# First feed-forward of a vision tower on one core: every picked expert matrix copied and made the stationary operand, 32 columns at a time

### What does this kernel compute?

```python
last = hidden_states[:, -1, :]
logits = gelu(last @ Wp1 + bp1, approximate=False) @ Wp2 + bp2
sel = argmax(softmax(logits, axis=-1), axis=-1)          # one expert per image
w1 = W1[sel]                                             # (16, 256, 512)
w2 = W2[sel]                                             # (16, 512, 256)
h = gelu(einsum('bsh,bhf->bsf', hidden_states, w1) + b1[sel][:, None, :], approximate=False)
reasoned = einsum('bsf,bfh->bsh', h, w2) + b2[sel][:, None, :]
out = hidden_states + 0.3 * (reasoned @ Wo + bo)
```

### Which lines change?

In the up product the roles are swapped: 32 columns of the picked matrix stand in TensorE, and the 36 tokens of an image stream past them. Four such pieces fill 128 output partitions, so a pair takes 64 matmuls of 36 columns for the up product and 64 for the down product. Outputs now have features on the partitions: GELU writes `hgT` at once, VectorE copies the down product into `rT` at once, and the transposes, their copies, and the ScalarE copy `rr` are gone. Every picked matrix, both images', is copied first. VectorE copies the first image's up and down matrices (and both down matrices of pairs 0 and 1), ScalarE the second image's. The second half's predictor uses Tanh, from which VectorE works out the exponentials, in place of Exp, so ScalarE changes no tables there. The orders of work on TensorE, VectorE and ScalarE in the stage are written anew, and GpSimd zeroes the padding of `hgT` earlier on.

```diff
@@ constants
+COLUMNS = 32
+UP_SETS = 3
+W2_DVE = 2
+        def up_second(p):
+            return q[:, :, 0:FFN] if p % 2 else kqv[:, :, 0:FFN]
+        def down_second(p):
+            flat = hg.rearrange("p b n -> p (b n)") if p % 2 else sc.rearrange("p b n -> p (b n)")
+            return flat[:, 0:FC * EMB].rearrange("p (k n) -> p k n", k=FC)
...
@@ ScalarE
+            def second_matrix(p):
+                act.wait_ge(S["pick_ready"], p // HPAIRS + 1)
+                if p >= 2:
+                    act.wait_ge(S["f1_mm"], p - 1)
+                r = (2 * p + 1) % 8
+                second_expert[p] = act.value_load(pick[r:r + 1, p // HPAIRS, 0:1], min_val=0, max_val=EXP - 1)
+                act.activation(up_second(p), w1a[:, bass.ds(second_expert[p], 1), :, :], ACT.Copy)\
+                   .then_inc(S["w1_second"], 1)
...
+            def down_matrix(p):
+                act.wait_ge(S["f2_mm"], p - 1)
+                act.activation(down_second(p), w2a[:, bass.ds(second_expert[p], 1), :, :], ACT.Copy)\
+                   .then_inc(S["w2_copied"], 1)
...
+            for p in range(PAIRS):
+                hidden_gelu(p)
+                if p >= W2_DVE:
+                    down_matrix(p)
+                if p == 0:
+                    predictor_gelu(1)
                 if p == 1:
-                    predictor_gelu(1)
+                    predictor_tanh(1)
                 if p == 2:
-                    act.preload_act_table_set("natural_log_exp_and_others")
-                    predictor_exp(1)
-                    act.preload_act_table_set("gelu_and_others")
+                    one_hot_columns(1)
+                if p + 2 < PAIRS:
+                    second_matrix(p + 2)
...
@@ VectorE
+            one_hot(0)
             first_matrix(0)
             centre(1, 1, h)
+            first_matrix(1)
+            dve.wait_ge(S["w2a_in"], 32)
+            down_matrix(0, 0)
+            down_matrix(0, 1)
+            scale(1, 1, xn)
+            first_matrix(2)
+            down_matrix(1, 0)
+            down_matrix(1, 1)
+            dve.wait_ge(S["bias_ready"], 1)
+            residual(0)
+            first_matrix(3)
+            predictor_logits(1)
+            predictor_pick(1)
+            one_hot(1)
+            for p in range(PAIRS):
+                reasoned_rows(p)
+                if p + 2 < PAIRS:
+                    down_matrix(p + 2, 0)
+                if p < HPAIRS:
+                    first_matrix(HPAIRS + p)
                 if p == 0:
+                    residual(1)
+                if p == HPAIRS - 1:
                     add_ffn(0)
+                if p == HPAIRS:
                     centre(2, 0, h)
...
@@ TensorE
+            def features_up(p):
+                if p >= UP_SETS:
+                    pe.wait_ge(S["f1_gelu"], p - UP_SETS + 1)
+                for i in range(2):
+                    pe.wait_ge(S["w1_second" if i else "w1_copied"], p + 1)
+                    w = up_second(p) if i else w1s[:, p % 2, :, :]
+                    toks = slice((2 * p + i) * SEQ, (2 * p + i + 1) * SEQ)
+                    for k in range(FC):
+                        o = 2 * SEQ * k + SEQ * i
+                        for c in range(CH):
+                            for at in range(0, 128, COLUMNS):
+                                pe.matmul(ps[at:at + COLUMNS, p % UP_SETS, o:o + SEQ],
+                                          w[:, c, 128 * k + at:128 * k + at + COLUMNS], xn[:, c, toks],
+                                          start=(i == 0 and k == 0 and c == 0), stop=False)
...
+            def features_down(p):
+                pe.wait_ge(S["f1_gelu"], p + 1)
+                if p >= 2:
+                    pe.wait_ge(S["r_ready"], p - 1)
...
+                            for at in range(0, 128, COLUMNS):
+                                last = pe.matmul(ps[at:at + COLUMNS, 3 + p % 2, o:o + SEQ],
+                                                 w[:, k, 128 * c + at:128 * c + at + COLUMNS],
+                                                 hgT[:, p % 2, k, 64 * i:64 * i + SEQ], start=False,
+                                                 stop=(i == 1 and c == CH - 1 and k == FC - 1))
                 last.then_inc(S["f2_mm"], 1)
...
+            turn_hot(0)
+            features_up(0)
+            variance(1, 1)
+            features_up(1)
+            predictor_up(1)
+            features_down(0)
+            predictor_down(1)
+            features_up(2)
+            features_down(1)
+            features_up(3)
+            turn_hot(1)
+            features_down(2)
+            features_up(4)
+            features_down(3)
+            features_up(5)
+            features_down(4)
+            reasoned(0)
+            features_up(6)
+            features_down(5)
+            pe.wait_ge(S["ffn_added"], 1)
+            mean(2, 0, h)
+            features_up(7)
+            features_down(6)
+            variance(2, 0)
+            features_down(7)
```

More of the change, by code:

```diff
@@ L401, in tower @@
             "p1_mm", "p1_act", "p2_mm", "p2_logit", "p2_exp", "pick_ready", "hot_ready", "hot_mm", "hot_columns",
-            "pad_zero", "w1_copied", "w1_second", "w2_copied", "f1_mm", "f1_gelu", "f1_t", "f1_T_ready", "f2_mm", "f2_ready", "f2_t",
+            "pad_zero", "w1_copied", "w1_second", "w2_copied", "f1_mm", "f1_gelu", "w2_first", "f2_mm",
             "r_ready", "wo_mm", "ffn_added",
@@ L596, in _ @@
             pool.wait_ge(S["kx_dve"], HALVES)
+            pool.memset(hgT.rearrange("p b k (i s) -> p (b k i) s", i=2)[:, :, SEQ:], 0.0)
             bias_step(3)
@@ L807, in predictor_gelu, with predictor_tanh @@
                    .then_inc(S["p1_act"], 1)
+            def predictor_tanh(t):
+                act.wait_ge(S["p2_logit"], t + 1)
+                act.activation(ex8[:, t, :], lg[:, t, :], ACT.Tanh, bias=nmx[:, t:t + 1], scale=0.5)\
+                   .then_inc(S["p2_exp"], 1)
             def predictor_exp(t):
@@ L822, in _ @@
             predictor_exp(0)
[L824 to L831, removed]
-            act.preload_act_table_set("gelu_and_others")
+            second_expert = {}
             def second_matrix(p):
@@ L837, in second_matrix @@
                 if p >= 2:
-                    act.wait_ge(S["f2_mm"], p - 1)
[L840 to L863, removed]
+                    act.wait_ge(S["f1_mm"], p - 1)
@@ new lines, in second_matrix @@
+                r = (2 * p + 1) % 8
+                second_expert[p] = act.value_load(pick[r:r + 1, p // HPAIRS, 0:1], min_val=0, max_val=EXP - 1)
+                act.activation(up_second(p), w1a[:, bass.ds(second_expert[p], 1), :, :], ACT.Copy)\
+                   .then_inc(S["w1_second"], 1)
+            act.wait_ge(S["w1a_in"], 16)
+            act.wait_ge(S["score_mm"], PAIRS)
+            second_matrix(0)
+            square(1, 1)
+            one_hot_columns(0)
+            second_matrix(1)
@@ new lines, in _, with hidden_gelu @@
+            inverse_root(1, 1)
+            act.preload_act_table_set("gelu_and_others")
+            def down_matrix(p):
+                act.wait_ge(S["f2_mm"], p - 1)
+                act.activation(down_second(p), w2a[:, bass.ds(second_expert[p], 1), :, :], ACT.Copy)\
+                   .then_inc(S["w2_copied"], 1)
+            act.wait_ge(S["w2a_in"], 32)
+            def hidden_gelu(p):
+                act.wait_ge(S["f1_mm"], p + 1)
+                if p >= 2:
+                    act.wait_ge(S["f2_mm"], p - 1)
+                src = ps[:, p % UP_SETS, 0:FC * 2 * SEQ].rearrange("p (k i s) -> p (k i) s", k=FC, i=2)
+                dst = hgT[:, p % 2, :, :].rearrange("p k (i s) -> p (k i) s", i=2)
+                act.activation(dst[:, :, 0:SEQ], src, ACT.Gelu).then_inc(S["f1_gelu"], 1)
@@ L864, in _ @@
+            for p in range(PAIRS):
[4 more added lines that the diff above has]
+                    predictor_gelu(1)
                 if p == 1:
-                    predictor_gelu(1)
-                if 1 <= p <= PAIRS:
-                    second_matrix(p - 1)
+                    predictor_tanh(1)
                 if p == 2:
-                    act.preload_act_table_set("natural_log_exp_and_others")
-                    predictor_exp(1)
-                    act.preload_act_table_set("gelu_and_others")
+                    one_hot_columns(1)
+                if p + 2 < PAIRS:
+                    second_matrix(p + 2)
@@ L873, in _ @@
                 if p == 3:
-                    one_hot_columns(1)
+                    act.wait_ge(S["pad_ready"], 1)
+                    with nc.allow_non_contiguous_dma(reason="one number a row"):
+                        act.dma_start(xd.rearrange("(b p) f -> p b f", p=TILE)[:, :, EMB], pad_id[:, :].bitcast(F32))\
+                           .then_inc(S["prefilled"], 16)
                 if p == PAIRS - 1:
                     act.preload_act_table_set("natural_log_exp_and_others")
-                if p == PAIRS + 1:
@@ L1184, in predictor_logits @@
```

(107 more changed lines are left out.)

### What did one profiled run look like?

How to read it: one execution, slowest core, us unless ns; L and a number is a source line. 1 busy time by engine, 2 the same in 40 slices (tenths; PEclk the granted TensorE clock), 3 DMA queues, 4 the chain that set the end, 5 groups by cost and what they waited for, 6 DMA issues and landing times.

```text
span 313.3 us, 6605 instructions
## 1 busy us (share of the span) xinstructions
PE 285.1 (91%) x2341; PEld 229.6 (73%) x2341; DVE 201.2 (64%) x464; ACT 160.4 (51%) x314; POOL 123.2 (39%) x125
## 2 busy tenths in 40 slices
PE   8989999999998999979897999899987999999990
PEld 5968876773434455756566988899986999999890
DVE  0656776464587323989985797669485877644336
ACT  2646757565553453344515584656754675444400
POOL 7096575322892002000000069966796053223220
PEclk9999999999999999999999999999999999999997
DMA  7999300009999972800003000084228622211144
GB/s 234 411 439 429 144 3 3 2 8 325 291 159 180 178 108 71 355 6 0 0 3 142 2 0 2 0 319 168 81 66 284 230 67 85 88 50 37 41 141 130
DMA packets 24031, 41.39 MB, mean 132 GB/s; under 512 B 8032, under 2 KB 17864, under 8 KB 23488
## 3 DMA queue, kind: packets, MB, share of 16 engines
q1 hardware_dynamic: 15328, 34.11, 35.3%
q10 hardware_dynamic: 7024, 3.37, 5.7%
q0 software_dynamic: 1648, 3.50, 3.4%
HBM read 30.78 MB, written 10.19 MB: 131 GB/s over the span
## 4 chain that ended last, share of the span: by engine, by line
PE 68%; DVE 16%; ACT 8%; issue 5%; DMA 1%; DVEq 1%; ACTq 1%; SPq 0%
PE ps L1681 11%; PE ps L1683 10%; PE ps L1682 10%; PE ps L1661 4%; PE ps L1667 3%; PE ps L1883 3%; PE ps L1914 3%; PE ps L1756 3%; PE ps L1675 3%; PE ps L1770 3%; PE ps L1734 2%; PE ps L2280 2%; DVE acc L1646 2%; DMA X<-patches 1%; PE ps L1657 1%
## 5 line engine op out<-in xcount | busy, mean ns | idle before, releaser
L651 POOL TENSOR_TENSOR wslot<-wraw,wslot 128x352 fp32r<-128x352 f32 (+1 forms) x34 | 34.2, 1007 | 2.5
L693 POOL DMA_INDIRECT yd<-yrow,xrow x16 | 17.8, 1111 | 42.0 <-ACT yrow L1039 42.0
L667 POOL CAST rows<-cst 96x6 uint32<-96x6 f32 x2 | 0.3, 190 | 58.3 <-DVE xlo L1092 58.3
L898 ACT ACTIVATE wslot<-wraw 128x1408 fp32r<-128x1408 f32 (+1 forms) x19 | 21.2, 1121 | 1.9 <-issue 1.9
L1681 PE MATMUL ps<-wslot,xT_hi 128*128 x64 | 21.9, 343 | 0.0
L1683 PE MATMUL ps<-wslot,xT_hi 128*128 x64 | 20.6, 323 | 0.0
L1682 PE MATMUL ps<-wslot,xT_lo 128*128 x64 | 20.6, 323 | 0.0
L1883 PE MATMUL ps<-w1a,xn 128*64 x32 | 16.0, 607 | 0.5 <-issue 0.4
L1613 DVE TENSOR_TENSOR hp<-sil_t,ps 128x352 f32<-128x352 f32 x16 | 8.3, 520 | 12.4 <-PE ps L1683 8.6
L1883 PE MATMUL ps<-w1s,xn 128*64 128x512 f32 x32 | 15.6, 605 | 0.6 <-DVE w1s L1233 0.6
L707 ACT ACTIVATE sq<-xc 128x576 f32<-128x576 f32 x10 | 6.8, 682 | 17.7 <-DVE xc L1070 17.7
(11 more groups left out here) (295 smaller groups left out, 941.4 us busy)
## 6 DMA issues: line engine op xcount, KB each, us to landing
xd<-pad SPq DMA_DIRECT2D x1, 6144.0 KB, 43.7
wraw<-moe_gu SPq DMA_DIRECT2D x7, 704.0 KB, 6.0
w1a<-w1x SPq DMA_DIRECT2D x1, 4096.0 KB, 17.6
w2a<-w2x SPq DMA_DIRECT2D x1, 4096.0 KB, 25.4
wraw<-moe_down SPq DMA_DIRECT2D x6, 384.0 KB, 6.4
wraw<-moe_gu ACTq DMA_DIRECT2D x3, 704.0 KB, 4.5
xrow<-xd SPq DMA_DIRECT2D x16, 128.5 KB, 2.1
fw<-ffn_w SPq DMA_DIRECT2D x2, 1024.0 KB, 9.0
```

Of the source, the lines that this page charges most:

```text
L651: pool.tensor_tensor(lo[:, piece], raw[:, piece], hi[:, piece].bitcast(F32), ALU.subtract)\
L693: pool.indirect_dma_start(yd, bass.IndirectOffsetOnAxis(xrow[t % ROW_SLOTS][:, EMB:EMB + 1].bitcast(U32), 0), yrow[:, t % 2, :], None).the ...
L898: act.activation(hi, raw, ACT.Copy).then_inc(S["w_hi"], 1)
```

### How fast was the old version?

| | before |
|---|---|
| median of 3 runs (lowest to highest) | 316.14 us (314.9 to 316.56) |
| the profiled execution: its own time, its span | 315.15 us, 313.3 us |
| busy in the whole span: PE, DVE, ACT, POOL | 285.1, 201.2, 160.4, 123.2 us |
| 68 to 84 us: PE, DVE, ACT, POOL busy; granted clock | 14.89, 8.94, 7.65, 6.71 of 16 us; 1.00 |
| 84 to 98 us: the same | 12.85, 10.44, 8.37, 11.41 of 14 us; 1.00 |
| 98 to 124.4 us: the same | 25.58, 9.04, 10.43, 1.49 of 26.4 us; 1.00 |
| 124.4 to 137.7 us: the same | 11.36, 12.20, 5.72, 0.20 of 13.3 us; 1.00 |

### Faster or slower?

Slower: a run takes 8.7% more time than it did.

| | before | after |
|---|---|---|
| median (lowest to highest) | 316.35 us (314.9 to 318.2) | 344.29 us (341.73 to 345.96) |
| ratio, 95% interval | | 1.087 (1.078 to 1.096) |
| profiled execution: its own time, its span | 315.15 us, 313.3 us | 345.01 us, 343.2 us |
| last product of the stage begins | 124.42 us | 151.96 us |

By its median the kernel became slower by 27.9 us. Between the two profiled executions the spans differ by 29.9 us and the stage's end by 151.96 - 124.42 = 27.5 us, so nearly all of the loss lies in the first feed-forward.

What follows compares the result with a forecast made beforehand. The prediction took VectorE's copies as the limit: until about 95 us, then about 24 us, so the last product begins near 120 in place of 124.4 us; 316.1 - 4 = 312 us, 8 times in 10 between 305.5 and 318.5 us.

Steps and rivals of the forecast that it cites:

- The step that failed: Feed-forward stage, TensorE: a pair's 128 matmuls take about 1.1 us, about 1.4 us with biases, so the copies become the limit.
- the same term: TensorE's time for a pair in the feed-forward stage: 128 matmuls, at 32 in 0.28 us, take about 1.1 us.
- the sum: First feed-forward: VectorE kept until about 95 us, then copies about 24 us; last product near 120 us, 4 us saved.
- The rival on record: Stage's end and 8 us behind: idle TensorE's clock halves, costing the gain and about 3 us more, 319 us; slower 0.25.
- The prices of the copies: Copies in the stage: 0.69 us on VectorE, 2.83 us while GpSimd works, 1.06 us on ScalarE.
- the first half of the sum: Feed-forward stage: eight copies, normalisation, a residual and the second pick keep VectorE until about 95 us.
- 24 us of VectorE's copies behind the pick: After about 95 us, VectorE's eight result copies, ten matrix copies and the other residual take about 24 us.

### Why was the prediction wrong?

- **The main cause.** The change cut the products into pieces so small that TensorE waited for its own instructions. Its matmul records rose from 2341 to 4165, each with a weight load, and in the stage TensorE stopped after every 256 instructions until the next block of 16.4 KB was there: 36.7 us of stops, in a stage that ended 27.5 us later. It went on 1.2 to 1.5 us behind the end of an instruction packet each time, at half the clock as at the full one. With three quarters of the small matmuls left out and wide products of zeros taking about the same TensorE time, the kernel took 312.62 us in place of 344.29 us; with pieces of 64 columns, and so half of the records, the stops fell to 2.2 us and the time to 324.55 us.

- **The step that failed.** The prediction took TensorE's time for a pair from a short run of the same matmul form in the attention stage (32 records in 0.28 us), put 1.4 us a pair, and held the matrix copies to be the limit in place of TensorE. Measured from the first up product to the stage's last product (70.94 to 151.96 us), a pair took 10.1 us, with stops on TensorE and not copies at the end of the waits. The rate of the short run holds only while instructions are at hand: a block of 128 records (one record is one entry of a matmul in the trace) runs in 1.32 us at the full clock, but the next came 3.3 to 4.1 us after it, from start to start, with quiet DMA queues, and 6.7 to 7.6 us after it with loaded ones. A short run ahead of a pause can't show what a long run will do. That the instructions come through a queue of their own stood on the page of the kernel before (20 packets, 0.33 MB), and the prediction had no term for it.

- **A second slip in the same term.** A pair has 128 matmuls in the program, but the trace has two records for each fp32 matmul, so 256 records a pair. The prediction divided 128 by 32 and so had half of the work: about 1.1 us, where 2 x 1.32 = 2.6 us was measured ahead of the stops. By itself it cost little of the 27.9 us: the run with a quarter of the small matmuls carried about as much TensorE work (by the full clock, as an estimate, 0.7 us of them and 1.7 us of zeros a pair) and took 312.62 us. But in that run TensorE, and no copy, set the pace from 94 us on, so the true TensorE time would have left the copies less of a limit than the sum had it. The slip also hid that a pair takes two blocks of instructions, not one.

- **Transfers.** The 6 MB write of zeros and the 24 KB write of single numbers ran in the stage, before and after. Before, the instruction queue moved three packets in 64 us there, and TensorE's idle time without a known releaser was 0.4 us; after, it moved 17 packets in 89 us. With both writes moved behind the stage the kernel took 329.55 us, so about 14.7 of the 27.9 us come from instructions held up by other traffic; about 13 us are lost even with those writes away.

- **The rival on record.** The prediction named the granted clock as the strongest way to a slower kernel, at 319 us. The clock did fall, from 1.00 to 0.50 at about 78 us, behind a stop of 3.8 us, and stood there in most of the stage until about 136 us, behind 4 us of wide products, but it is not the main cause. The blocks started 3.55 to 4.11 us apart at half the clock and 3.29 to 3.86 us at the full one; moving the two writes gave 14.7 us at a clock that stayed at 0.61 to 0.62 in most of the stage. With wide products of zeros added, the clock's mean rose from 0.901 to 0.963 and the kernel took 347.22 us; with quiet queues the zeros held the clock at 1.00 and it took 333.54 us, but these two runs also gave TensorE some 34 us more to do. At the stage's end, where the rival was priced, the clock was back at 1.00, and the last product's first eight records took 2.21 us as before. In the changed kernel the fall cost some 2 us at the product with Wo for the first half (4.07 us in place of 2.11 us). The run with 128 columns standing came out at 383.79 us and doesn't tell the two apart, because loading 128 columns for each 36-column stream cost 0.113 us a record at the full clock and 0.213 us at half.

- **What was right, and what was luck.** The prices of the copies held (0.69 us on VectorE, 2.84 us against GpSimd, 1.06 us on ScalarE). So did the first half of the sum, VectorE kept until about 95 us: with three quarters of the small matmuls left out the second pick ended at 92.9 us, and TensorE's longest wait was for a VectorE copy (3.2 us). That this run came out at 312.62 us, with the last product at 122.38 us, next to the 312 us and 120 us of the sum, is in part luck: the sum had 24 us of VectorE's copies behind the pick, and the run had 28.6 us there (93.74 to 122.38 us) that TensorE set, products of zeros among its work.

### What carries over to other kernels?

Before a product is cut into smaller matmuls, count the instructions (in this trace an fp32 matmul is two matmul records and two weight loads) and compare the time of 256 of them with the time of a block: here 128 records with their loads came no faster than one block in 3.3 to 4.1 us over a long stretch, or in about 7 us beside a 6 MB write. By that, as an estimate, a piece should take at least 30 ns of TensorE a record (3.8 us over 128); the 64-column pieces, at 31 ns (64 in 1.99 us) and 54 ns at half the clock, had 2.2 us of stops. Signs in a profile are "issue" in front of TensorE in the middle of a product, at equal counts of records, and more packets in the instruction queue; transfers that no work in the stage waits for can be moved out of it.

### What did the runs show of the hardware that was not expected?

- A small transfer of tiny pieces held instructions up as long as a large one: 24 KB in 4-byte packets lay behind the 6.35 us stop (113.33 to 119.69 us), which was 1.69 us with that write moved.
- What other transfers lengthened was the time until an instruction packet began, more than the packet: in the midst of the 6 MB write it took 1.15 to 1.22 us, and 0.88 to 1.48 us with quiet queues, but it began 4.3 to 5.1 us after TensorE had gone on with the block before, in place of 1.0 to 1.7 us.
- The granted clock fell with no idle time ahead of it: with 128 columns standing and 36-column streams, TensorE was busy for 16.00 of 16 us and 14.00 of 14 us, and the clock was 0.69 and then 0.50, which is 1.2 GHz (in the profiled run of 388.30 us; the mean clock of the whole kernel was 0.825 in it and 0.836 to 0.851 in the other five). The Trainium skill, "TensorE: Matmul & The Clock Gate", section "Part 1: The HAM clock gate", says that the level follows how busy the engine has been; as far as busy time is read from the profile's records, in which the ends of matmuls are modelled, this run does not agree.
- Filling TensorE's stops was almost free: about 34 us of added products of zeros (by their time at the full clock) cost 2.9 us in the changed kernel and, by the medians, 4.0 us with quiet queues (2.0 us between the two profiled runs), with the clock raised by them in both.
